# Second attention: TensorE subtracts a half unit's maximum before, not after, the scores of the next half unit

### What does this kernel compute?

```python
def _L1_xattn_ref(query, key, value, Wq, bq, Wk, bk, Wv, bv, Wo, bo):
    ...
    q = _split_heads(query @ Wq.T + bq)
    k = _split_heads(key @ Wk.T + bk)
    v = _split_heads(value @ Wv.T + bv)
    scores = jnp.einsum('bhqd,bhkd->bhqk', q, k) / jnp.sqrt(jnp.float32(D_K))
    probs = jax.nn.softmax(scores, axis=1)
    attn = jnp.einsum('bhqk,bhkd->bhqd', probs, v)
    B, H, S, Dk = attn.shape
    combined = attn.transpose(0, 2, 1, 3).reshape(B, S, H * Dk)
    return combined @ Wo.T + bo
...
x = x + _L1_xattn_ref(_layernorm(x, axis=-1), ctx_1024, ctx_1024, ...)
```

### What does the change do?

In the loop over batches, each pair `scores(next half unit); shift(this half unit)` is turned round: the shift comes first, then the scores. The other steps keep their places behind each pair. Which instructions are run, and the waits of each step, are the same.

```diff
--- before.py
+++ after.py
@@ -1312,8 +1312,8 @@
             scores(0, 0, 0, 0)
 
             def body(b, par, first, last, ahead):
+                shift(b, 0, 0)
                 scores(b, 0, 1, par)
-                shift(b, 0, 0)
                 if ahead:
                     if first:
                         pe.wait_ge(q.parted, 2)
@@ -1323,40 +1323,40 @@
                 if not first:
                     pe.wait_ge(x_ready, 6 * b - 5)
                     step_y(2 * b - 2)
+                shift(b, 0, 1)
                 scores(b, 1, 0, par)
-                shift(b, 0, 1)
                 if not first:
                     values(b - 1, 2, 1 - par)
+                shift(b, 1, 0)
                 scores(b, 1, 1, par)
-                shift(b, 1, 0)
                 if ahead:
                     step_q(b + 2)
+                shift(b, 1, 1)
                 scores(b, 2, 0, par)
-                shift(b, 1, 1)
                 if not first:
                     values(b - 1, 3, 1 - par)
                 if ahead:
                     pe.wait_ge(k.parted, b + 2)
                     step_k(b + 2, par)
+                shift(b, 2, 0)
                 scores(b, 2, 1, par)
-                shift(b, 2, 0)
                 if ahead:
                     q.subtract(pe, b + 2, par, 0, ps_b, minus_i)
                     k.subtract(pe, b + 2, par, 0, ps_k, minus_i)
+                shift(b, 2, 1)
                 scores(b, 3, 0, par)
-                shift(b, 2, 1)
                 if not first:
                     pe.wait_ge(x_ready, 6 * b - 2)
                     step_y(2 * b - 1)
+                shift(b, 3, 0)
                 scores(b, 3, 1, par)
-                shift(b, 3, 0)
                 values(b, 0, par)
                 if ahead:
                     k.subtract(pe, b + 2, par, 1, ps_k, minus_i)
                     q.subtract(pe, b + 2, par, 1, ps_b, minus_i)
+                shift(b, 3, 1)
                 if not last:
                     scores(b + 1, 0, 0, 1 - par)
-                shift(b, 3, 1)
                 values(b, 1, par)
                 if not last:
                     if ahead:
```

### What did one profiled run look like?

How to read it: one execution, slowest core, us unless ns; L and a number is a source line. 1 busy time by engine, 2 the same in 40 slices (tenths; PEclk the granted TensorE clock), 3 DMA queues, 4 the chain that set the end, 5 groups by cost and what they waited for, 6 DMA issues and landing times. The chain is left out here.

```text
span 1748.8 us, 37776 instructions
## 1 busy us (share of the span) xinstructions
PE 1476.1 (84%) x13155; PEld 1210.5 (69%) x13246; DVE 1226.3 (70%) x2335; ACT 887.7 (51%) x1879; POOL 1048.0 (60%) x785
## 2 busy tenths in 40 slices
PE   3799999999977865888887877684699999999996
PEld 2577677777656654565565655383599999999996
DVE  3477877777866871988988889649655556565653
ACT  1566666666643324655555554220155556555553
POOL 3776766667414530766766667500377777777774
PEclk9899999999988996999999999856799999999998
DMA  6646565555500014343443434094377777777784
GB/s 211 169 134 193 158 173 159 167 173 153 155 25 30 0 34 108 95 109 100 109 112 98 107 98 103 20 358 153 99 209 212 216 211 212 221 202 222 204 222 113
DMA packets 113211, 255.58 MB, mean 146 GB/s; under 512 B 12480, under 2 KB 72128, under 8 KB 106880
## 3 DMA queue, kind: packets, MB, share of 16 engines
q1 hardware_dynamic: 72432, 151.31, 29.5%
q0 software_dynamic: 37440, 102.26, 21.6%
q10 hardware_dynamic: 3280, 1.25, 0.3%
HBM read 193.70 MB, written 61.08 MB: 146 GB/s over the span
## 5 line engine op out<-in xcount | busy, mean ns | idle before, releaser
L1113 POOL TENSOR_TENSOR c_pr<-c_ex,c_rden 128x1024 f32<-128x1024 f32 x128 | 254.2, 1988 | 158.2 <-DVE c_rden L1166 146.0
L1940 PE MATMUL e_ps_y<-e_w_high,e_hT 128*128 128x256 f32 x1248 | 231.7, 285 | 10.7 <-DMA e_w_low<-weights_low,low_at 10.5
L1924 PE MATMUL e_ps_h<-e_rowsT,e_w_high 128*128 128x256 f32 x1248 | 239.1, 284 | 1.6 <-DMA e_w_low<-weights_low,low_at 1.6
L336 ACT ACTIVATE a_pr<-a_ps_s,a_nmx 128x256 f32<-128x256 f32 x512 | 202.6, 493 | 57.0 <-DVE a_nmx L475 56.8
L1757 ACT ACTIVATE e_h<-e_ps_h,e_b_now 128x256 f32<-128x256 f32 x312 | 129.6, 466 | 168.8 <-PE e_ps_h L1924 152.5
L1147 DVE TENSOR_REDUCE c_mxb<-c_ps_s 128x64 bf16<-128x1024 f32 x128 | 152.3, 1191 | 75.9 <-PE c_ps_s L1267 72.7
L1924 PEld LDWEIGHTS e_ps_h<-e_rowsT,e_w_high 128*128 128x128 f32 x1248 | 201.3, 193 | 2.0 <-issue 2.0
L1940 PEld LDWEIGHTS e_ps_y<-e_w_high,e_hT 128*128 128x128 f32 x1248 | 191.0, 189 | 14.6 <-issue 14.1
L1815 POOL DMA_INDIRECT e_w_low<-weights_low,low_at x156 | 163.1, 1046 | 61.6 <-issue 36.6
L1027 ACT ACTIVATE c_ex<-c_ps_s 128x1024 f32<-128x1024 f32 x128 | 131.6, 1028 | 120.6 <-PE c_ps_s L1276 120.5
L1861 DVE TENSOR_TENSOR e_hT<-e_h,e_hT 128x512 fp32r<-128x512 f32 x156 | 108.3, 695 | 111.9 <-ACT e_hT L1765 111.1
(11 more groups left out here) (222 smaller groups left out, 3327.7 us busy)
## 6 DMA issues: line engine op xcount, KB each, us to landing
a_w_whole<-in_w SPq DMA_DIRECT2D x16, 1024.0 KB, 7.4
weights_low<-a_w_low SPq DMA_DIRECT2D x16, 1024.0 KB, 5.5
w<-in_w SPq DMA_DIRECT2D x8, 2048.0 KB, 22.6
k_parts<-a_k_parts SPq DMA_DIRECT2D x16, 384.0 KB, 2.6
q_parts<-a_q_parts SPq DMA_DIRECT2D x16, 384.0 KB, 4.6
a_k_stacked<-k_parts SPq DMA_DIRECT2D x16, 384.0 KB
a_q_stacked<-q_parts SPq DMA_DIRECT2D x16, 384.0 KB, 4.7
k_parts<-c_k_parts SPq DMA_DIRECT2D x16, 384.0 KB, 3.4
```

Of the source, the lines that this page charges most:

```text
L336: last = act.activation(pr[:, par, QT * i + t, :], ps_s[:, par, i, t, :], ACT.Exp, bias=nmx[:, par, QT * i + t:QT * i + t + 1], scale=-1.0)
L1113: pool.tensor_tensor(pr[:, i, :, qs].rearrange("p h q -> p q h"), ex[:, i % 2, qs, :], rden[:, (2 * i + u) % DENS, :].unsqueeze(2).to_broa ...
L1924: last = pe.matmul(ps_h[:, f, :], w1_pair((w_high, w_low)[a], p)[:, c, P * (f % 2):P * (f % 2 + 1)], rowsT[b][:, c, :], start=c == 0 and ( ...
L1940: last = pe.matmul(ps_y[:, t, :], hT[a][:, p % 2, i, P * t:P * (t + 1)], w2_pair((w_high, w_low)[b], p)[:, i, :], start=p == 0 and t == 0 ...
```

### What were the times without the change?

| | before |
|---|---|
| median of 3 runs | 1752.55 us (1750.56 to 1755.87) |
| profiled execution, its own time | 1750.59 us |
| its span in the trace | 1748.8 us |
| busy in the span | PE 84%, DVE 70%, POOL 60%, ACT 51% |
| second attention in the trace | first scores 690.4 us, last exponential 1119.0 us |
| 720 to 1080 us (360 us), busy | PE 296.0, DVE 318.4, POOL 245.1, ACT 202.2 us |
| maxima (`c_mxb`) | 128, median 1.162 us |
| exponentials (`c_ex`) | 128, median 1.025 us |

### What did the forecast say?

VectorE's back-to-back work and the seam's DMA wait bound each batch; +0.25 - 0.48 = -0.2 us a batch, near -3 us in 13, 2 us given back: about -1 us of 1752.55, so 1752 us, range 1744 to 1762.

### What happened to the run time?

The edit saved 1.0% of the run time.

| | before | after |
|---|---|---|
| median | 1751.55 us (1748.72 to 1755.87, 4 runs) | 1733.99 us (1733.38 to 1735.89, 4 runs) |
| ratio, 95% interval | | 0.9899 (0.9877 to 0.9922) |
| span of the profiled execution | 1748.8 us | 1731.6 us |
| second attention, first scores | 690.4 us | 694.7 us |
| its last exponential | 1119.0 us | 1103.3 us |

The changed kernel is 1.0% faster. The attention took 20.0 us less. The work ahead of it ended 4.3 us later in this execution and the work behind it was 1.5 us shorter: -20.0 + 4.3 - 1.5 = -17.2 us. The code ahead is the same, and that start lay between 690.4 and 696.3 us over the eight traces of this study, so the 4.3 us are no effect of the change.

A forecast was written before the change was run, and what follows sets the result against it.

The forecast's parts named there:

- That two loops hold a batch: Second attention: VectorE runs back to back inside a batch; at the seam TensorE waits for stacked queries by DMA, 2.65 us average.
- VectorE waits about 0.8 us around the key projection where it did not before, and 0.48 us more at the start of a batch: Scores wait for the previous half unit's maximum, and a shift precedes a batch's first scores: together 1.3 us a batch added.
- The shift fills the stall and comes off the chain, 0.48 us a batch: At the seam, the shift runs inside the DMA stall, taking 0.48 us off the chain through value projection to next DMA.
- The step that failed: Net per batch: +0.25 us overrun at the seam, -0.48 us for the shift, -0.2 us, near -3 us in 13 batches.
- The strongest way to the other side: VectorE's new wait is 1.3 us, the DMA lands no earlier, 13 batches grow 0.5 us each: 1759 us; slower, chance 0.26.

### Why was the prediction wrong?

The forecast was no difference, 1752 us with a range of 1744 to 1762; measured were 1733.99 us, ratio 0.9899.

**The main cause.** Before, at 14 of the 15 seams between two batches, TensorE stalled 1.73 to 3.18 us for the DMA that stacks the next batch's queries. In or just behind the stall its granted clock fell in 13 of these 14 (0.54 to 0.72 on average up to the next batch's second scores), and the work behind it ran slow: the value product up to 1.96 us instead of 1.12, the value projection up to 3.17 instead of 2.00. From the first scores of a batch to the second it took 5.50 us in the seam compared and 3.87 us after the change, 1.63 us less for the same work; a batch fell by 1.86 us (27.48 to 25.62 us). The changed order puts the shift into the stall, and from 720 to 1060 us it leaves there a wait of 0.67 us for the maximum and one of at most 0.40 us for the DMA; the clock stays at its upper level (0.94 to 1.00 on average from 720 to 1060 us). It was shown by filling the stall with four useless matmuls and moving no shift: ratio 0.9892 (0.9855 to 0.9929), the same as the change. And in the kernel before the two seams with no stall for this DMA and with one of only 1.73 us kept the clock at 1.00, and the latter took 3.88 us.

The Trainium skill, "TensorE: Matmul & The Clock Gate", section "HAM oscillation — how this bites in real kernels", tells of a matmul kernel that waits some 3 to 5 us for DMA at every tile, so that the clock falls again and each tile starts slow. This case's trace shows the same pattern behind stalls that were mostly shorter: it fell at all 13 seams with a stall of 2.00 to 3.18 us, to 0.62 in the window behind the stall that was compared.

Step by step:

- **That two loops hold a batch**, VectorE's back-to-back work and the DMA that ends in the stall: right. With four useless matmuls in the stall and the clock at 1.00, TensorE still stalled 10.3 us in 12 seams for the DMA. It is also why the slow seam cost in full: the DMAs that stack the next queries wait until ScalarE has copied the value projection out of PSUM. In the seam compared that copy began at 879.87 us and those DMAs were issued from 881.22 us on.
- **VectorE waits about 0.8 us around the key projection where it did not before, and 0.48 us more at the start of a batch**: the first right in kind and somewhat too large, the second not seen. The new wait around the key projection was 0.55 us in the batches read. At the start of a batch VectorE had waited 2.23 us before in the batch compared, and 0.55 us after. All of VectorE's waits for scores in 720 to 1060 us came to 10.7 us, 0.8 us a batch, against 30.8 us before.
- **The shift fills the stall and comes off the chain, 0.48 us a batch**: right in kind, and it is the smaller part. From the first scores of a batch to ScalarE's copy of the value projection the time fell by 2.06 us (5.70 to 3.64 us). If 0.48 us of it is the shift, the other 1.58 us are the clock. (The 1.63 us above end at the batch's second scores instead.)
- **The step that failed**: the work behind the stall was put down with the same length before and after. The sum had 0.25 - 0.48 = -0.2 us a batch, and a batch fell by 1.86 us; the missing term is -1.6 us, and over 13 batches that is 21 us. The trace of the kernel before had it: the granted clock was 0.94 on average from 720 to 1060 us, and the value projection took 2.96 us where the key projection of the same shape took 1.99.
- **The strongest way to the other side**, 1759 us by a wait of VectorE of 1.3 us around the key projection: did not come; the wait was 0.55 us.

The prediction had no term for the start of the attention, where the change lost time. In the two kernels with the pairs inside a batch turned (the changed one, and the one with all pairs turned but the seam's) the first copy of a value projection began 28.7 and 31.6 us behind the first scores, in the six others 25.7 to 26.8 us, and the granted clock of the first 25 us was 0.72 and 0.64 against 0.76 to 0.78. This is one execution of each kernel, and no run tested the cause.

What stays open is how little idle time is enough. Turning only the seam's pair split the stall into a wait of 1.14 us and one of about 0.5 to 1.3 us; the clock then fell at some seams (1.14 and 1.04 us: 6.41 us from scores to scores at 0.50) and not at others (1.14 and 0.65 us: 3.45 us at 1.00; 1.14 and 1.03 us: 3.45 us), so the length of the waits alone does not tell, and the kernel took 1736.35 us. With only the seam's pair left in the old order no stall for the DMA was above 1.6 us from 720 to 1060 us, and the clock was 1.00 on average. Yet in that kernel's first batch a wait of 1.71 us for a maximum, shortly behind one of 0.92 us, was followed by 0.50 from 715 to 720 us. How much of the change's gain comes from the shift put into the stall and how much from the seven other pairs, which shorten the stall, is not parted cleanly: the seam's pair alone gave 0.9937, the seven others alone 0.9927, and their intervals overlap.
